# Scores two steps behind the Q/K projection in place of three, with changes to the drain, the projection order and the tail

**Trace summary.** How to read it: one execution, slowest core, us unless ns; L and a number is a source line. 1 busy time by engine, 2 the same in 40 slices (tenths; PEclk the granted TensorE clock), 3 DMA queues, 4 the chain that set the end, 5 groups by cost and what they waited for, 6 DMA issues and landing times.

```text
span 648.2 us, 12940 instructions; the slowest of 8 cores (643.3 to 648.2 us)
## 1 busy us (share of the span) xinstructions
PE 604.6 (93%) x3608; PEld 319.5 (49%) x3664; DVE 394.7 (61%) x859; ACT 319.9 (49%) x936; POOL 203.6 (31%) x398
## 2 busy tenths in 40 slices
PE   0799999999999999999999999889999999999990
PEld 0545444445566666666666665334444444444440
DVE  5886010202567777777777777434888884775766
ACT  3263100101678888888888887603543340435244
POOL 7123343231555555555555555400100100000000
PEclk9999999999999999999999999999999999999996
DMA  8999959940447777777677774994586679456464
GB/s 222 261 248 223 169 86 156 169 76 1 66 67 131 132 131 131 131 131 133 130 131 131 131 132 82 163 199 130 184 241 214 187 225 338 118 153 230 140 206 182
DMA packets 35030, 102.33 MB, mean 158 GB/s; under 512 B 18946, under 2 KB 18946, under 8 KB 28674
## 3 DMA queue, kind: packets, MB, share of 16 engines
q0 software_dynamic: 10944, 67.11, 47.9%
q1 hardware_dynamic: 24018, 34.38, 22.4%
HBM read 114.07 MB, written 16.78 MB: 202 GB/s over the span
## 4 chain that ended last, share of the span: by engine, by line
PE 74%; issue 7%; DMA 7%; ACT 5%; DVE 5%; DVEq 0%; POOL 0%; ACTq 0%; POOLq 0%
PE bank L650 34%; PE bank L724 18%; PE bank L611 16%; DMA Wp<-proj_wt 5%; ACT fbuf L953 2%; PE bank L691 2%; ACT junk L947 2%; DMA xbuf<-x_shard 2%; PE bank L667 1%; DVE fbuf L1137 1%; DVE bnst L991 1%; PE bank L588 1%; PE bank L678 1%; PE bank L627 1%; PE bank L693 0%
## 5 line engine op out<-in xcount | busy, mean ns | idle before, releaser
L650 PE MATMUL bank<-lnT,wbf 128*128 128x347 bf16 (+2 forms) x1249 | 238.2, 337 | 1.7
L650 PEld LDWEIGHTS bank<-lnT,wbf 128*128 128x128 bf16 x1280 | 113.2, 98 | 81.0
L921 ACT ACTIVATE tstrip<-tstrip,soft 128x80 f32<-128x80 f32 x256 | 89.3, 350 | 51.9 <-DVE soft L1117 51.9
L724 PE MATMUL bank<-Wp,attnT 128*128 128x512 bf16 x500 | 111.4, 379 | 3.2 <-DMA Wp<-proj_wt 1.6
L611 PE MATMUL bank<-vwbf,lnT 128*128 128x512 bf16 x499 | 111.5, 381 | 1.0 <-issue 0.4
L724 PE MATMUL bank<-Wf,attnT 128*128 128x512 fp8e4 x512 | 110.7, 379 | 0.0
L496 POOL TENSOR_TENSOR tstrip<-tstrip,maskb 128x160 f32<-128x160 f32 x128 | 62.4, 488 | 96.2 <-DVE tstrip L1032 93.4
L724 PEld LDWEIGHTS bank<-Wf,attnT 128*128 128x128 bf16 x512 | 50.1, 98 | 60.4
L724 PEld LDWEIGHTS bank<-Wp,attnT 128*128 128x128 bf16 x512 | 49.2, 98 | 61.1 <-issue 3.5
L611 PEld LDWEIGHTS bank<-vwbf,lnT 128*128 128x128 bf16 x512 | 49.8, 98 | 59.5 <-issue 1.4
L532 POOL COPY Vt<-VTOK 16x512 bf16<-16x512 bf16 x60 | 36.3, 606 | 82.3 <-DVE VTOK L1026 54.0
(11 more groups left out here) (110 smaller groups left out, 694.8 us busy)
## 6 DMA issues: line engine op xcount, KB each, us to landing
fwstage<-ffn_wt SPq DMA_DIRECT2D x32, 512.0 KB, 6.0
wbf<-qk_strips POOLq DMA_DIRECT2D x32, 512.0 KB, 7.1
xbuf<-x_shard POOLq DMA_DIRECT2D x8, 1024.0 KB, 17.8
Wp<-proj_wt POOLq DMA_DIRECT2D x4, 2048.0 KB, 33.5
xre<-x_shard POOLq DMA_DIRECT2D x8, 1024.0 KB, 7.6
y_scratch<-abuf POOLq DMA_DIRECT2D x8, 1024.0 KB, 5.1
ybuf<-y_scratch SPq DMA_DIRECT2D x8, 1024.0 KB, 7.3
out<-fbuf POOLq DMA_DIRECT2D x7, 1024.0 KB, 9.3
```

Source lines behind the costliest of these rows:

```text
L650: last = t.matmul(qkbanks[gg % 3][:, 0:wd], wslot(2 * ph + is_k)[:, kc * 128:(kc + 1) * 128], lnT[:, kc * TOK + c0:kc * TOK + c0 + wd], st ...
L724: last = t.matmul(bank(i), attnT[:, kc * OWN + 128 * t_:kc * OWN + 128 * t_ + 128], rhs, start=(kc == 0), stop=(kc == 15))
L921: last = s.activation(ts3(m)[:, u, :], ts3(m)[:, u, :], AF.Exp, bias=neg_max(m)[:, u:u + 1], accum_out=total(m)[:, u:u + 1])
```

**Timings so far.**

| | us |
|---|---|
| median of 3 runs (649.11 to 651.14) | 649.13 |
| the profiled execution | 649.88 |
| its span, slowest core (all 643.3 to 648.2) | 648.2 |
| PE busy | 604.6 (93%) |
| DVE busy | 394.7 (61%) |
| ACT busy | 319.9 (49%) |
| POOL busy | 203.6 (31%) |

**Computes.**

```python
def attn(x, qkv_w, proj_w, proj_b):      # dim 2048, 32 heads of 64, window 8
    qkv = (x @ qkv_w.T).reshape(Bb, Nn, 3, H, hd).transpose(2, 0, 3, 1, 4)
    q, k, v = (qkv[0], qkv[1], qkv[2])
    attn = jnp.einsum('bhnd,bhmd->bhnm', q, k) * scale
    m = _local_mask(WINDOW, Nn)          # (w - d/2)/w for i-w <= j < i+w, else 0
    attn = jnp.where(m != 0.0, attn * m, -jnp.inf)
    attn = jax.nn.softmax(attn, axis=-1)
    out = jnp.einsum('bhnm,bhmd->bhnd', attn, v)
    return out @ proj_w.T + proj_b

def ffn(x, weight, gamma, beta, ln_weight, ln_bias):
    xn = (x - mean) * jax.lax.rsqrt(var + EPS) * ln_weight + ln_bias
    quant_w = jnp.sign(weight)
    scale = jnp.max(jnp.abs(weight))
    out = jnp.einsum('bsk,ok->bso', xn, quant_w)
    return out * scale * gamma + beta

x = x + _layernorm(attn(_layernorm(x), ...))
x = x + _layernorm(ffn(_layernorm(x), ...))
```

**Change tried.** LAG_S goes from 3 to 2, and LAG_T, which is LAG_S + 3, from 6 to 5. At the loop's end GpSimd normalizes before it issues the loads of projection weights, and x and the layer norm parameters are loaded by SyncE (on another queue, after FFN strip 28). The projection group (1, 2) is moved ahead of (0, 3). The y tiles 5 to 7 are not stored and loaded back: they stay in abuf. The last tile's y is scaled earlier, and the residual of tile 6 is added by GpSimd in four blocks in place of VectorE.

```diff
@@ -37,13 +37,14 @@
 V_ITEMS = ([(0, vt) for vt in range(8)] + [(0, 8)] + [(1, vt) for vt in range(8)]
            + [(2, vt) for vt in range(8)] + [(2, 8)] + [(3, vt) for vt in range(8)])
 STEPS = 64
-LAG_S = 3
+LAG_S = 2
 LAG_T = LAG_S + 3
 PAIR = 2 * KWIN
 ACT_APPLIES = (0, 5, 7)
 LEAD = 1
 FFN0 = 1 + NT - LEAD
 SLOTS = FFN0 + NT
+SPILLED = NT - 3
 NBANK = 8
 HS = 1024
 ATT_STRIPS = 27
@@ -340,7 +341,7 @@
 
 
 
-    lead = [("p", t_, ng) for t_, ng in ((0, 0), (0, 1), (1, 0), (1, 1), (2, 0), (2, 1), (0, 2), (0, 3))]
+    lead = [("p", t_, ng) for t_, ng in ((0, 0), (0, 1), (1, 0), (1, 1), (2, 0), (2, 1), (0, 2), (1, 2), (0, 3))]
     rest = [("p", t_, ng) for t_ in range(LEAD, NT) for ng in range(4) if ("p", t_, ng) not in lead]
     ffn = [("f", t_, ng) for t_ in range(NT) for ng in range(4)]
     order = lead + rest + ffn
@@ -356,6 +357,7 @@
     bank_mm = sem("t_bank_mm")
     evacd = sem("t_evacd")
     xre_in = sem("t_xre_in")
+    xre0_in = sem("t_xre0_in")
     a_sq = sem("t_a_sq")
     a_var = sem("t_a_var")
     a_rstd = sem("t_a_rstd")
@@ -384,6 +386,7 @@
     f_bias = sem("t_f_bias")
     f_normed = sem("t_f_normed")
     out_made = sem("t_out_made")
+    summed_g = sem("t_summed_g")
     out_done = [sem(f"t_out_done{i}") for i in range(3)]
     v_own = Count(nc, "v_own")
     s_own = Count(nc, "s_own")
@@ -401,7 +404,7 @@
         return fbuf[:, (t_ % 3) * D:(t_ % 3 + 1) * D]
 
     def yt(t_):
-        return ybuf[:, (t_ % 2) * D:(t_ % 2 + 1) * D]
+        return ybuf[:, (t_ % 2) * D:(t_ % 2 + 1) * D] if t_ < SPILLED else at(t_)
 
     def bank(i):
         return mbanks[i % NBANK][:]
@@ -429,6 +432,11 @@
             q.dma_start(out=maskb[:], in_=masks[1]).then_inc(mask_in[1], 16)
             q.dma_start(out=projb[:], in_=bias_bc[0]).then_inc(projb_in, 16)
             for i in range(32):
+                if i == ATT_STRIPS + 2:
+                    q.wait_ge(group_mm, 5 * STEPS // 4)
+                    q.dma_start(out=xre[:], in_=x_hbm[HALO:HALO + 128, :]).then_inc(xre0_in, 16)
+                    q.dma_start(out=lnw[:], in_=lnwb_bc[0]).then_inc(lnp_in[0], 16)
+                    q.dma_start(out=lnb[:], in_=lnwb_bc[1]).then_inc(lnp_in[1], 16)
                 if i >= 2:
                     q.wait_ge(signed, i - 1)
                     q.wait_ge(amaxed, i - 1)
@@ -460,10 +468,10 @@
             load_y(1)
             turn(6)
             turn(7)
-            for t_ in range(2, NT):
+            for t_ in range(2, SPILLED):
                 load_y(t_)
             for ng in range(4):
-                q.wait_ge(out_made, NT + ng)
+                q.wait_ge(out_made, NT - 1 + ng)
                 q.dma_start(out=block(out_hbm[OWN - 128:OWN, :], ng), in_=block(ft(NT - 1), ng)).then_inc(last_out, 16)
             q.wait_ge(last_out, 64)
 
@@ -537,13 +545,6 @@
                 g, r_ = G - LAG_S, G - LAG_S - 2
                 if step(G) and G % 4 in (1, 2) and 1 <= G // 4 < 15:
                     load_strip(2 * (G // 4 + 1) + G % 4 - 1)
-                if G == STEPS:
-                    g_.wait_ge(group_mm, 5 * STEPS // 4)
-                    load_proj(2)
-                    load_proj(3)
-                    g_.dma_start(out=xre[:], in_=x_hbm[HALO:HALO + 128, :]).then_inc(xre_in, 16)
-                    g_.dma_start(out=lnw[:], in_=lnwb_bc[0]).then_inc(lnp_in[0], 16)
-                    g_.dma_start(out=lnb[:], in_=lnwb_bc[1]).then_inc(lnp_in[1], 16)
                 if step(r_):
                     g_.wait_ge(recip, r_ + 1)
                     if r_ >= 2:
@@ -552,8 +553,14 @@
                                   rtotal(r_)[:, :, None].broadcast_to([128, 4, 16]))
                     g_.tensor_mul(pu(r_).rearrange("p (u c) -> p u c", c=SUB), ts3(r_)[:, :, 0:SUB],
                                   rtotal(r_)[:, :, None].broadcast_to([128, 4, SUB])).then_inc(normed, 1)
+                if G == STEPS:
+                    g_.wait_ge(group_mm, 5 * STEPS // 4)
+                    load_proj(2)
                 if step(g):
                     bias(g, 0)
+                if G == STEPS:
+                    load_proj(3)
+                if step(g):
                     bias(g, 1)
             for s_ in range(1, SLOTS + 1):
                 if s_ == 4:
@@ -562,15 +569,22 @@
                 j = s_ - 1
                 if job(j):
                     g_.wait_ge(y_made, j + 1)
-                    if j:
-                        g_.wait_ge(y_out, 16 * j)
-                    g_.dma_start(out=y_hbm[128 * j:128 * j + 128, :], in_=at(j)).then_inc(y_out, 16)
+                    if j < SPILLED:
+                        if j:
+                            g_.wait_ge(y_out, 16 * j)
+                        g_.dma_start(out=y_hbm[128 * j:128 * j + 128, :], in_=at(j)).then_inc(y_out, 16)
                     if j + 1 < NT:
                         g_.dma_start(out=xre[:], in_=x_hbm[HALO + 128 * (j + 1):HALO + 128 * (j + 2), :]
                                      ).then_inc(xre_in, 16)
                 u = s_ - FFN0 - 1
+                if u == NT - 2:
+                    g_.wait_ge(f_normed, NT - 1)
+                    for ng in range(4):
+                        g_.tensor_add(block(ft(u), ng), block(ft(u), ng), block(yt(u), ng)).then_inc(summed_g, 1)
+                    g_.wait_ge(summed_g, 4)
                 if 0 <= u < NT - 1:
-                    g_.wait_ge(out_made, u + 1)
+                    if u < NT - 2:
+                        g_.wait_ge(out_made, u + 1)
                     g_.dma_start(out=out_hbm[128 * u:128 * u + 128, :], in_=ft(u)).then_inc(out_done[u % 3], 16)
             for i in range(3):
                 g_.wait_ge(out_done[i], 16 * len(range(i, NT - 1, 3)))
@@ -951,13 +965,12 @@
                     rstd(sc(u, 14), sc(u, 14), u + 1, f_var, epsv).then_inc(f_rstd, 1)
                     s.wait_ge(f_bias, u + 1)
                     s.activation(ft(u), ft(u), AF.Identity, bias=sc(u, 15), scale=sc(u, 14)).then_inc(f_normed, 1)
+                if u == NT // 2:
+                    s.wait_ge(xn_made, NT)
+                    s.activation(yt(NT - 1), yt(NT - 1), AF.Identity, bias=sc(NT - 1, 8), scale=-1.0).then_inc(last_y, 1)
                 if u == NT - 2:
                     s.wait_ge(f_sq, NT - 1)
                     for ng in range(4):
-                        if ng == 3:
-                            s.wait_ge(y_in[(NT - 1) % 2], 16 * ((NT - 1) // 2 + 1))
-                            s.activation(yt(NT - 1), yt(NT - 1), AF.Identity, bias=sc(NT - 1, 8), scale=-1.0
-                                         ).then_inc(last_y, 1)
                         s.wait_ge(last_made, ng + 1)
                         s.activation(block(junk, ng), block(ft(NT - 1), ng), AF.Square,
                                      accum_out=fin[:, 4 + ng:5 + ng]).then_inc(last_sq, 1)
@@ -1219,7 +1232,10 @@
                 if job(j):
                     v.wait_ge(a_rstd, j + 1)
                     v.tensor_mul(sc(j, 8), sc(j, 5), sc(j, 7))
-                    v.wait_ge(xre_in, 16 * (j + 1))
+                    if j:
+                        v.wait_ge(xre_in, 16 * j)
+                    else:
+                        v.wait_ge(xre0_in, 16)
                     v.wait_ge(a_sq, j + 1)
                     v.scalar_tensor_tensor(at(j), at(j), sc(j, 7), xre[:], ALU.mult, ALU.add,
                                            accum_out=sc(j, 9)).then_inc(y_made, 1)
@@ -1232,8 +1248,9 @@
                 if job(j):
                     v.wait_ge(y_made, j + 1)
                     stats_of(sc(j, 9), sc(j, 10), sc(j, 11), sc(j, 12), y_sq, j + 1, y_var)
-                if job(p):
-                    v.wait_ge(y_in[p % 2], 16 * (p // 2 + 1))
+                if job(p) and p < NT - 2:
+                    if p < SPILLED:
+                        v.wait_ge(y_in[p % 2], 16 * (p // 2 + 1))
                     v.wait_ge(f_normed, p + 1)
                     v.tensor_add(ft(p), ft(p), yt(p)).then_inc(out_made, 1)
                 take(3)
```

**Outcome.** New time over old: 1.029, so slower.

The changed kernel takes 669.62 us (median; 667.58 to 670.29), against 651.14 us for the kernel before in the same rounds: a ratio of 1.029, with a 95% interval of 1.027 to 1.032. It is slower by 18.5 us.

A forecast was written before the change was run, and what follows sets the result against it. TensorE was taken to bound the kernel through the attention loop. From 649.1 us, +10 for the loop, -1.5 for the drain and -2 for the tail gave 655.6, put at 654.5 us with some stall absorbed; range 647.5 to 659.0.

The forecast's parts named there:

- the direction: Whole kernel: slower by over 0.3%, given a chance of 0.75; within 0.3% had 0.08, faster 0.17.
- the mechanism of the loop: Attention loop: a phase's first scores wait on TensorE for VectorE's key copy of that same phase, about 0.75 us.
- the loop: Attention loop: 12 to 13 phases times a stall of 0.8 us make about +10 us.
- the drain: Behind the loop, up to the last projection weights: less TensorE idling, partly lost to delayed weights, counted as -1.5 us.
- the tail: Kernel's end: VectorE takes the last bank without first adding tile 6, counted as -2 us.
- an allowance of 1.1 us: Attention loop: some of the stall would be absorbed, taking the forecast from 655.6 to 654.5 us.
- The rival: Attention loop, from the early key copy experiment: whole softmax chain lacks room, kernel within 5 us of base; no chance given.
- The number of phases: Attention loop: early phases without FFN weight preparation escape the stall, leaving 12 to 13 of 16 phases.
- The stall itself: Attention loop, first scores of a phase: a wait of about 0.75 us for the key copy, 0.8 in the sum.
- the delay: Drain: x and layer norm parameters on another queue beside the last projection weights delay them; the drain's 3.5 us becomes -1.5 us.
- VectorE's addition of tile 6: Tail: its 2.29 us before the last bank come off the path when GpSimd does it.
- the later store of tile 6: Tail: eats little of the gain from moving tile 6's addition to GpSimd, leaving -2 us.

**Why the prediction had the direction right and the size wrong.**

The forecast was 654.5 us, with 647.5 to 659.0 as the range; the kernel takes 669.6 us. The direction was right, and so was the mechanism of the loop. Every term of the sum was too kind: the loop by 6.4 us, the drain by 4.1, the tail by 2.7, and an allowance of 1.1 us had nothing behind it.

**The main cause.** The slowdown is TensorE standing in front of the scores once per phase, until VectorE has copied that phase's first keys out of PSUM. With three steps of lag the copy had been made a step earlier. With two it comes too late, since it stands in VectorE's order behind the reciprocal, which waits for ScalarE's exponentials and, once the FFN weights are prepared, stands behind VectorE's own maximum over them. Moving this one copy ahead of the second mask took the kernel from 667.7 to 655.5 us; the stretch from the first to the last Q/K matmul fell from 272.3 to 259.8 us. (The FFN's input isn't transposed in these kernels; with that alone the changed kernel takes 667.7 us.) Setting the lag back to three, with all the rest kept, gave 650.2 us, against 649.4 for the kernel before in the same series; the lag alone, in the kernel before, gave 666.1 us. The rival, that two steps leave the whole softmax chain too little room, fell: with this copy and ScalarE's half of one query copy moved forward, and the lag at two, a phase takes 16.21 us, what it took before.

**The loop was put at +10 us and cost +16.4 us.** The prediction multiplied about 0.8 us, one stall, by 12 to 13 phases. Two parts of it failed.
- The number of phases. It held that the early ones, in which VectorE and ScalarE have no FFN weights to prepare, would escape. They did not: the scores waited in 15 of the 16 phases. The second phase's and the third's, ahead of that preparation, waited 0.29 and 0.36 us, and a phase there was 0.9 and 0.7 us longer than with both copies moved; from the fourth on the wait was 0.59 to 1.04 us, and a phase mostly 1.04 us longer. So the exponentials and the order of VectorE's program were enough for a stall. Whether the FFN weights' maximum, 1.21 us on VectorE right ahead of the reciprocal, makes up the rest was not tried.
- A second wait. In the kernel before, ScalarE's copy of its half of the phase's second query group ended 0.17 us before TensorE's next slot for scores (305.23 + 0.58 against 305.98). At the shorter lag the scores of that slot need it: with the key copy out of the way, they start 0.36 us after its end. The two rows of the kernel before:

  ```profile
  305.23 0.58 ACT L844 CAST QX<-bank 64x512 bf16<-64x512 f32 x1
  ...
  305.98 0.20 PE L667 MATMUL bank<-KT,QX 128*128 128x80 bf16 x1
  ```

  That costs 0.17 to 0.19 us a phase. The prediction counted only the copy that came too late, not the one that came barely in time. Moving it forward shortened the loop's stretch by 3.2 us and the kernel by 1.9 us, of which the times alone leave some doubt.

The stall itself was sized well: 0.75 us by the difference of the two times, 0.8 in the sum, 0.85 measured. Adding 0.85 and 0.18 gives the measured 1.04 us of a late phase. The further 1.1 us that the prediction took off, as stall that would be absorbed, had nothing behind it; nothing was absorbed.

**The drain was put at -1.5 us and cost about +2.6 us.** Here the step that failed is to count a drain as gained that ends in a wait for a transfer. The shorter lag did save TensorE 2.9 us up to the point where it had no more to do without the last weights (33.5 us from the last Q/K matmul, with one group of 3.4 us more in it, against 33.0). But the weights landed at a time that depended little on what TensorE did: 34.4 to 34.7 us behind the last Q/K matmul in the three kernels whose x and layer norm parameters (2 MB) went behind them on the same queue, at either lag, and 37.9 to 39.1 us in the five whose 2 MB went over another queue beside them. In the changed kernel it was 39.1 us, against 34.6. So the next group started 4.5 us later for 3.45 us of work moved ahead of it: 1.05 us lost. The prediction had named the delay, and put it too low. With the key copy moved, putting these loads back behind the weights cut the wait from 5.1 to 1.2 us and the kernel from 655.5 to 650.7 us. The Trainium skill says that each DMA engine takes turns between the queues that have work for it (DMA: Bandwidth & Descriptors, Queues, rings and completion order). The traces agree: in that pair of kernels x on the other queue, issued between the two blocks of weights, landed at 435.5 us, ahead of the last weights, which kept TensorE until 444.1 us; behind them on their queue it landed at 443.4 us, and TensorE had the weights at 440.5 us.

The rest of the 2.6 us is the clock, which the prediction did not have at all. After the 5.6 us wait TensorE's granted clock was 0.50, that is 1.2 GHz, for about 3.2 us, which costs about 1.6 us. After waits of 1.2 to 1.7 us, in the kernel before, with the lag put back and with x put back behind the weights, it stayed at 1.00, that is 2.4 GHz. So a wait of 5.6 us cost 1.6 us more than its own length. This is also why, with both copies moved and the lag at two, the kernel still took 653.6 us, against 650.2 at a lag of three. The phases are equally fast. But TensorE, which comes earlier to the weights, waits 6.1 in place of 1.5 us for them, and they land 0.9 us later; behind this wait the clock stays at 0.50 for 4.7 us, which costs about 2.3 us.

**The tail was put at -2 us and cost 0.7 us on the slowest core.** Here the step that failed is to count VectorE's addition of tile 6 as gone once GpSimd does it, and the later store of tile 6 as nearly free. The addition's 2.29 us are off VectorE's way: it takes the last bank 0.1 us behind TensorE's end, where it took it 3.05 us behind. But GpSimd needs 5.70 us for it, and in this time VectorE's operations with two inputs in SBUF are held up: 1.05 in place of 0.69 us, 0.77 and 0.85 in place of 0.16 us. Of the 2.9 us won, 1.3 are left when the last tile's stores are issued. The store of tile 6 is issued only 1.7 us ahead of them, in place of 4.1 us; the DMA engines are busy for 0.99 of the next 4 us, in place of 0.59 of the first two and 0.82 of the other two, and from the first of these issues to the span's end are 8.9 us in place of 6.95. From TensorE's end to the span's end, the eight cores took 12.2 to 14.7 us before (median 13.1), and 11.9 to 15.5 us after (median 12.3). Five cores gained 1.1 to 2.1 us; three, among them the slowest, lost 1.5 to 2.5 us. The later GpSimd began to add, the longer the tail: it began 4.4 us before TensorE's end on the four cores with tails of 11.9 us, 3.7 us before it on the one with 12.7, and 2.4, 2.2 and 1.4 us before it on those with 14.3, 14.7 and 15.5 us. At the old lag, with all the rest of the change, the tails were 11.9 to 15.7 us (median 12.3). The two causes, VectorE held up and the stores together, are read from the trace and were not tried alone.

The sum on the slowest core: 0.9 us that its loop started later, 16.4 for the loop, 1.05 for the weights, 1.6 for the clock and 0.7 for the tail make 20.6 us, and the spans differ by 20.6 us (668.8 less 648.2). These are the two profiled executions, which lie 20.4 us apart; the medians lie 18.5 us apart.

**What to carry to other kernels.**

Before a stage of a software pipeline is moved a step closer, list for each of its inputs when the producer finishes and when the consumer would now start, including those that arrive barely in time; a miss of 0.85 us in a loop of 16 rounds on the engine that bounds it is paid 16 times, and a producer that only stands badly in its engine's order can be moved, here without any new wait. When the work in front of a wait for a transfer is shortened, ask what else travels beside the transfer: TensorE stood longer, and then restarted slowly. An operation handed to GpSimd is not gone from VectorE if VectorE has operations with two inputs in SBUF to do in the same time.

**What the hardware showed that was not expected.**

GpSimd and VectorE get in each other's way by kind of operation. Beside GpSimd's additions, VectorE's operations with two SBUF inputs took 1.05 us (0.69 alone) for 512 elements, and 0.77 us (0.16 alone) even for a single element per partition, while in the same tail the one with an input in PSUM stayed at 0.69 us and the reductions at 0.16 us. The Trainium skill states that a VectorE instruction with two SBUF inputs contends with a GpSimd instruction that reads SBUF, and that one with at most one SBUF input, outside the modes that use both ports, does not (SBUF — State Buffer, Who interferes with whom). The trace agrees.

A short wait for a transfer and a long one are not the same for TensorE: after 1.2 to 1.7 us it went on at a granted clock of 1.00, after 4.1 to 6.1 us at 0.50. How long it then stayed there didn't follow from the wait's length: 6.0 us behind the shortest of these waits (4.14 us), 2.8 us behind one of 5.04 us, 3.2 us behind 5.63 us and 4.7 us behind 6.13 us.
